# Two-part maxima and a new order in three attention loops, recurrent cells kept transposed, and node scores from the projection's weights

## The edit

It has three parts. In the attention loops maxima travel as two bf16 parts and no longer as three, TensorE takes the product of maxima first at each position and then scatter and query products tile by tile, the later stages lie one position further behind, and VectorE spreads the steps on running maxima otherwise over the round; the exponent has a bias of one that cancels up to rounding. The recurrent state is kept with features on the partitions: biases become per-partition operands of ScalarE and VectorE, weights are the stationary operands, and the second half of a chunk's VectorE work comes after the first half of the next chunk's. The node scores come out of the projection, from eight more columns of its weights, and the clearing of the accumulators moves beside the loading of weights.

```diff
...
-    W3 = 3 * heads
...
+    W2 = 2 * heads
...
-    SUBTRACT, WEIGH, ADD = 7, 8, 9
-    PEAK, SCATTER = 8, 10
...
+    SUBTRACT, WEIGH, ADD = 8, 9, 10
+    PEAK, SCATTER = 9, 11
...
+    AGAIN = 7
     EARLY = 4
-    LINKS = 18
+    LINKS = 12
...
+                        act.activation(below[:, q, :], diff[:, q, :], ACT.Relu, bias=k.ones[:, 0:1],
+                                       scale=-1.0).then_inc(s_below, 1)
...
+                                       below[:, q, :].unsqueeze(2), ACT.Exp, bias=k.ones[:, 0:1],
+                                       scale=-1.0).then_inc(s_exp[q], 1)
                 def position(r, b, q):
+                    if q == 2:
+                        factors(r - 2)
                     if q == 3:
                         fresh(r, b)
...
+                def query(r, q, u):
                     if here(r):
...
+                        tile_of, = loaded(pe, q_regs, q * GRP + u, 1)
+                        if u == 0:
+                            pe.wait_ge(s_hot[q], r * 16 + 16)
+                            pe.wait_ge(s_used[(q - 2) % RND], r + (2 if q >= 2 else 1))
...
+                def scatter(r, b, q, u):
...
+                        if u == 0:
+                            pe.wait_ge(s_wtd[q], r + 3)
+                            pe.wait_ge(s_wide, r + 2)
+                        pe.wait_ge(s_acc[u], r * RND + (q + 1))
+                        pe.matmul(k.psum[:, SUM_BANK + u, 0:FW], hot[:, b, q * GRP + u, :], wtd[:, q, u, :],
+                                  start=True, stop=True).then_inc(s_sum[u], 1)
                 def position(r, b, q):
                     if q == 0:
                         load_round(pe, q_regs, r, 0)
...
+                    tops(*back(r, b, q, PEAK))
+                    for u in range(GRP):
+                        scatter(*back(r, b, q, SCATTER), u)
+                        query(r, q, u)
                     if q == 1:
...
                         to_rows(r - 1, 1 - b)
...
                     if q == 2:
...
                         to_columns(r - 1)
...
                     if q == 3:
                         to_nodes(r - 1, 1 - b)
...
                             c.mark(dve.tensor_copy(high, tail[:, :, :]))
                         if step == 2:
-                            c.mark(dve.tensor_tensor(tail[:, :, :], tail[:, :, :], high, ALU.subtract))
...
-                            c.mark(dve.tensor_copy(mid, tail[:, :, :]))
...
-                            c.mark(dve.tensor_tensor(tail[:, :, :], tail[:, :, :], mid, ALU.subtract))
...
-                            dve.tensor_copy(low, tail[:, :, :]).then_inc(s_tail, 1)
+                            c.settle()
+                            dve.tensor_tensor(low, tail[:, :, :], high, ALU.subtract).then_inc(s_tail, 1)
...
+                        if step == 1:
                             c.settle()
...
-                            c.mark(dve.tensor_tensor(rest[:, :, :], now, high, ALU.subtract))
...
-                            c.mark(dve.tensor_copy(mid, rest[:, :, :]))
...
-                            c.mark(dve.tensor_tensor(rest[:, :, :], rest[:, :, :], mid, ALU.subtract))
...
-                            dve.tensor_copy(low, rest[:, :, :]).then_inc(s_p3, 1)
+                            dve.tensor_tensor(low, now, high, ALU.subtract).then_inc(s_p3, 1)
...
                     ra, _, qa = back(r, b, q, ADD)
                     rs, bs, qs = back(r, b, q, SUBTRACT)
                     late, other = r - 1, 1 - b
+                    summed(rs, qs)
+                    if q == 3:
+                        moved(late, other, 5)
+                    multiplied(r, q)
+                    if q == 3:
+                        moved(late, other, 6)
+                        split(late, other, 0)
+                    subtract(rs, bs, qs)
+                    if q == 3:
+                        split(late, other, 1)
+                    add(ra, qa, 0)
+                    weigh(*back(r, b, q, WEIGH))
+                    if q == 2:
+                        moved(late, other, 0)
+                    add(ra, qa, 1)
+                    if q == 2:
+                        moved(late, other, 1)
+                    scored(r, b, q)
                     if q == 1:
                         tails(late, 0)
                     if q == 2:
...
+                        moved(late, other, 2)
+                    add(ra, qa, 2)
                     if q == 1:
                         tails(late, 1)
                     if q == 2:
...
+                        moved(late, other, 3)
+                    add(ra, qa, 3)
+                    if q == 0:
+                        scan(late, other)
                     if q == 1:
                         tails(late, 2)
+                        rescale(r - 2)
+                        load_round(dve, add_regs, r, 2 - ADD)
                     if q == 2:
                         moved(late, other, 4)
...
+def linear_columns(nc, k, name, x_t, w, bias, dst):
...
+            @block.tensor
+            def _(pe):
+                for b, at, n in parts:
+                    pe.matmul(k.psum[:, b, 0:n], w, x_t[:, at:at + n], start=True, stop=True).then_inc(s_full, 1)
+            @block.scalar
+            def _(act):
+                for b, at, n in parts:
+                    act.wait_ge(s_full, b + 1)
+                    act.activation(dst[:, at:at + n], k.psum[:, b, 0:n], ACT.Identity, bias=bias)
...
+def add_transposed(nc, k, name, src, X):
...
+                for c, (a, n) in enumerate(parts):
...
+            @block.vector
+            def _(dve):
+                for c, (a, n) in enumerate(parts):
+                    dve.wait_ge(s_full, c + 1)
+                    to = flat(X[:, a:a + n, :])
+                    dve.tensor_tensor(to, to, k.psum[:, c, 0:n * P], ALU.add)
...
+                (bias[:, 0:3], W["b_ih"].rearrange("(a p) -> p a", p=P)),
...
         steps(nc, "ggn_b", lambda link, dve: link(
...
+            dve.tensor_tensor(bias[:, 0:2], bias[:, 0:2], bias[:, 3:5], ALU.add)))
+        transpose_all(nc, k, "ggn_xt", X, a_t)
+        linear_columns(nc, k, "ggn_lin", a_t, wt[:, 6, :], bias[:, 6:7], h_t)
         for r in range(rounds):
             n = f"ggn{r}"
...
             linear(nc, k, f"{n}_m", [h_t], [wm[:, r, :]], D, lambda a, m: M[:, a:a + m, :])
             dense_sum(nc, k, f"{n}_sum", r, rounds, M, stream, a_t)
...
+            gru(nc, k, n, h_t, a_t, wt, bias)
+        add_transposed(nc, k, "ggn_fin", h_t, X)
...
+                for c, at, m in parts:
...
                     if c >= 2:
...
+                        pe.wait_ge(s_n, c - 1)
+                    for gate in range(2):
+                        pe.matmul(k.psum[:, b0 + gate, 0:m], wt[:, gate, :], xa, start=True, stop=False)
+                        pe.matmul(k.psum[:, b0 + gate, 0:m], wt[:, 3 + gate, :], xh, start=False, stop=True)\
+                            .then_inc(s_mm, 1)
+                    pe.matmul(k.psum[:, b0 + 3, 0:m], wt[:, 5, :], xh, start=True, stop=True)
+                    pe.matmul(k.psum[:, b0 + 2, 0:m], wt[:, 2, :], xa, start=True, stop=True).then_inc(s_mm, 1)
...
             def _(act):
...
+                def gates(c, m):
+                    for gate in range(2):
+                        act.wait_ge(s_mm, 3 * c + gate + 1)
+                        if c >= 2:
+                            act.wait_ge(s_d, 3 * (c - 1))
+                        act.activation(g[:, c % 2, gate, 0:m], k.psum[:, 4 * (c % 2) + gate, 0:m], ACT.Sigmoid,
+                                       bias=bias[:, gate:gate + 1]).then_inc(s_rz, 1)
+                def bend(c, m):
                     act.wait_ge(s_n, c + 1)
...
+                    act.activation(t[:, c % 2, 0:m], t[:, c % 2, 0:m], ACT.Tanh, bias=bias[:, 2:3]).then_inc(s_tanh, 1)
+                for c, at, m in parts:
+                    gates(c, m)
+                    if c >= 1:
+                        bend(c - 1, parts[c - 1][2])
+                bend(parts[-1][0], parts[-1][2])
...
+                s_mul = ctx.enter_context(signal(nc, f"{n}_s_mul"))
+                def before(c, m):
+                    b0, tt = 4 * (c % 2), t[:, c % 2, 0:m]
+                    dve.wait_ge(s_rz, 2 * c + 2)
+                    dve.wait_ge(s_mm, 3 * c + 3)
+                    dve.scalar_tensor_tensor(tt, k.psum[:, b0 + 3, 0:m], bias[:, 5:6], g[:, c % 2, 0, 0:m],
+                                             ALU.add, ALU.mult).then_inc(s_mul, 1)
+                    dve.wait_ge(s_mul, c + 1)
+                    dve.tensor_tensor(tt, tt, k.psum[:, b0 + 2, 0:m], ALU.add).then_inc(s_n, 1)
+                def after(c, at, m):
+                    tt, uu, h = t[:, c % 2, 0:m], u[:, c % 2, 0:m], h_t[:, at:at + m]
                     dve.wait_ge(s_tanh, c + 1)
...
+                    ch.link(dve.tensor_tensor(uu, h, tt, ALU.subtract))
+                    ch.link(dve.tensor_tensor(uu, uu, g[:, c % 2, 1, 0:m], ALU.mult))
```

(134 more changed lines are left out.)

118 lines of the change are left out of this document (14 added, 104 removed).

## What the kernel has to compute

```python
# L0, twice: attention over edges, 8 heads
a = (kw * q_i).sum(-1) * pri[:, etype].T / SQRT_D
amax = jax.ops.segment_max(a, dst, num_segments=n)
ex = jnp.exp(a - amax[dst])
den = jax.ops.segment_sum(ex, dst, num_segments=n)
agg = jax.ops.segment_sum((ex / (den[dst] + 1e-16))[..., None] * m, dst, num_segments=n)
# L2
h = x @ lin_w.T + lin_b
for i in range(weight.shape[0]):
    agg = jax.ops.segment_sum((h @ weight[i])[src], dst, num_segments=n_nodes)
    gi = agg @ w_ih.T + b_ih
    gh = h @ w_hh.T + b_hh
    ir, iz, inn = jnp.split(gi, 3, axis=-1)
    hr, hz, hn = jnp.split(gh, 3, axis=-1)
    r = jax.nn.sigmoid(ir + hr)
    z = jax.nn.sigmoid(iz + hz)
    n = jnp.tanh(inn + r * hn)
    h = (1.0 - z) * n + z * h
# L3, first layer: 4 heads of 64
h = (x @ W).reshape(-1, H, C)
s_src = jnp.sum(h * a_src[None], axis=-1)
s_dst = jnp.sum(h * a_dst[None], axis=-1)
e = jax.nn.leaky_relu(s_src[src] + s_dst[dst], NEG_SLOPE)
m = jax.ops.segment_max(e, dst, num_segments=n_nodes)
w = jnp.exp(e - m[dst])
```

## The kernel as it stood

| | us |
|---|---|
| median of 3 runs (5830.4 to 5839.46) | 5832.32 |
| profiled execution | 5830.59 |
| its span | 5828.5 |
| busy, TensorE matmul | 3999.6 (69%) |
| busy, VectorE | 3694.1 (63%) |
| busy, ScalarE | 1376.7 (24%) |
| busy, GpSimd | 1350.2 (23%) |

### Profiler output for the unedited kernel

The page is one execution under the profiler, slowest core; times in us unless marked ns, Lnnn a source line. Parts: engine busy times, 40 slices in busy tenths (PEclk is TensorE's granted clock), DMA queues, the critical chain, the costliest instruction groups (busy, mean ns, idle before and its releaser), DMA issues. The chain is left out here.

```text
span 5828.5 us, 82178 instructions
## 1 busy us (share of the span) xinstructions
PE 3999.6 (69%) x20675; PEld 2550.7 (44%) x20676; DVE 3694.1 (63%) x7307; ACT 1376.7 (24%) x3133; POOL 1350.2 (23%) x1357
## 2 busy tenths in 40 slices
PE   2687688875775766478566663857898547775376
PEld 1344343332334555333455542434554335554365
DVE  8988876664446777644666666770311546667798
ACT  2520000111012333101222211320100134443255
POOL 1420000000007776000766610000000056662000
PEclk7975699898895666689565566988999756666678
DMA  0001201112135555004555522956466055553341
GB/s 4 0 0 66 123 22 45 65 82 91 42 148 178 171 169 150 6 28 164 170 148 153 151 55 75 318 176 234 156 235 225 4 157 156 155 154 95 118 127 50
DMA packets 338751, 679.47 MB, mean 117 GB/s; under 512 B 48636, under 2 KB 239485, under 8 KB 316029
## 3 DMA queue, kind: packets, MB, share of 16 engines
q1 hardware_dynamic: 278653, 512.76, 25.8%
q0 software_dynamic: 59904, 164.51, 10.6%
HBM read 510.36 MB, written 166.75 MB: 116 GB/s over the span
## 5 line engine op out<-in xcount | busy, mean ns | idle before, releaser
L1035 POOL DMA_INDIRECT g_e_got<-relation_table,g_e_idx x832 | 806.9, 970 | 1922.0 <-ACT g_e_idx L958 1707.3
L1035 POOL DMA_INDIRECT ga_e_got<-gat_table,ga_e_idx x416 | 423.4, 1018 | 1485.8 <-ACT ga_e_idx L958 1364.0
L1661 PE MATMUL psum<-adj_hot_s,adj_hot_d 128*128 128x512 f16 (+1 forms) x2912 | 617.7, 375 | 138.0 <-issue 86.6
L1135 PE MATMUL psum<-g_e_wtd,g_e_hot 128*128 128x136 f32 x1664 | 437.3, 424 | 159.8 <-DVE g_e_wtd L1312 135.2
L1661 PEld LDWEIGHTS psum<-adj_hot_s,adj_hot_d 128*128 128x128 f16 x2912 | 276.3, 102 | 480.0 <-issue 152.5
L1135 PEld LDWEIGHTS psum<-g_e_wtd,g_e_hot 128*128 128x128 f32 x1664 | 352.7, 290 | 215.7 <-DVE g_acc L1325 177.6
L1644 DVE TENSOR_SCALAR adj_hot_s<-adj_wide,adj_node 128x3200 f16<-128x3200 f16 x416 | 435.3, 1046 | 0.0
L1915 PE MATMUL psum<-ggn_adj_buf,ggn_M 128*128 128x512 f32 (+1 forms) x1050 | 403.7, 547 | 2.5 <-PEq L653 2.5
L1088 PE MATMUL psum<-g_q,g_e_hot_q 128*128 x2496 | 333.5, 288 | 74.9 <-issue 44.5
L1135 PE MATMUL psum<-ga_e_wtd,ga_e_hot 128*128 128x260 f32 x832 | 330.2, 569 | 67.4 <-DVE ga_e_wtd L1312 66.1
L1088 PEld LDWEIGHTS psum<-g_q,g_e_hot_q 128*128 128x128 bf16 x2496 | 267.0, 116 | 130.9 <-issue 83.2
(11 more groups left out here) (497 smaller groups left out, 7422.8 us busy)
## 6 DMA issues: line engine op xcount, KB each, us to landing
ggn_adj_buf<-adjacency_t SPq DMA_DIRECT2D x75, 1600.0 KB, 7.3
relation_table<-g_tab_out SPq DMA_DIRECT2D x50, 1024.0 KB, 3.8
adjacency<-adj_cum SPq DMA_DIRECT2D x25, 1600.0 KB, 5.2
gd_ring<-adjacency_t SPq DMA_DIRECT2D x125, 320.0 KB, 3.0
g_e_hot_q<-by_dst_gather SPq DMA_DIRECT2D x208, 128.0 KB, 2.9
g_e_hot<-by_dst_scatter SPq DMA_DIRECT2D x52, 512.0 KB
g_e_hot_p<-by_dst_gather SPq DMA_DIRECT2D x208, 128.0 KB, 2.9
nb_cum<-adjacency SPq DMA_DIRECT2D x25, 1024.0 KB, 13.0
```

The costliest lines, as they stand in the source:

```text
L1035: pool.indirect_dma_start(got[:, q, u, :], None, table[:, :], bass.IndirectOffsetOnAxis(ap=idx[:, q, u:u + 1], axis=0)).then_inc(s_got[q], 16)
L1135: pe.matmul(k.psum[:, SUM_BANK + u, 0:FW], hot[:, b, q * GRP + u, :], wtd[:, q, u, :], start=True, stop=True).then_inc(s_sum[u], 1)
L1661: last = pe.matmul(k.psum[:, b, 0:n], hot_d[:, q, :], hot_s[:, q, at:at + n], start=False, stop=False, skip_group_check=True)
```

## Expected

It took GpSimd's gather issue to bound the first loop and VectorE's five operations the recurrent chunks. Savings of 155 (attention loops) + 95 (recurrent cells) + 30 (node scores) = 280 us gave 5550 us, range 5460 to 5650.

## Measured

Change in run time: -4.1%.

The kernel takes 5595.43 us (5588.27 to 5602.9) where it took 5835.8 us: a ratio of 0.9589, with a 95% interval of 0.9572 to 0.9606. The profiled execution has a span of 5589.3 us, 239.2 us less than before, at a mean granted clock of 0.786 (0.763 before).

| stretch | before | after | saved |
|---|---|---|---|
| start to first gather | 1750.2 | 1754.6 | -4.4 |
| first loop, gathers | 557.1 | 530.8 | 26.3 |
| to the second loop | 470.4 | 465.7 | 4.7 |
| second loop, gathers | 615.1 | 529.1 | 86.0 |
| to the recurrent layer | 539.0 | 532.6 | 6.4 |

A forecast was written before the change was run, and what follows sets the result against it.

The forecast's parts named there:

- The gathers as the floor: Attention loops: GpSimd's sixteen gathers a round, 0.95 us plus 0.31 us each, about 20.2 us, are where the gain stops.
- What frees the loops: Attention loops: taking the maxima first and dropping the third bf16 part should remove VectorE's 2.28 us idle and six split operations.
- The first loop's size: First attention loop: from a round of 22.1 us, 1.9 us a round at most, some 40 us over 26 rounds.
- The second loop's size: Second attention loop: 25 us a round, part of its stall without a releaser in the trace; 75 us counted.
- way to a slower kernel: All three new loop bodies stall as the second does, interleaved queries come late; 5 us a round, 5950 us; slower 0.03.
- The third loop: Third attention loop: 23.9 us a round, TensorE busy 79%; expected 22.3 us a round, 40 us in all.
- The recurrent cells: Recurrent layer: a chunk falls from 8.15 to 3.8 us, five VectorE operations; with the transposition gone, 95 us for three rounds.
- The node scores: Node scores: four VectorE passes over 6,400 elements, 8.6 us each less fixed cost, leave the path; 30 us.

## Review

### Why the prediction was nearly right in sum, and where its terms missed

The forecast was 5550 us in a range of 5460 to 5650; measured were 5595 us, a saving of 240 us where 280 were counted. The main cause of the gain is that the attention loops fell by 124 us, to the pace at which GpSimd issues gathers in them; some 57 of these 124 us are instruction loading that the second loop no longer meets. The recurrent layer fell by 73 us, to the pace of TensorE, and the node scores gave 29 us; the other 13 us lie in small pieces between them. That the sum came so near is in part luck: the terms of the first loop, the third loop and the recurrent cells were 64 us too large together, while two thirds of the second loop's gain came from a cause that the forecast did not have and 13 us were not counted at all.

**The gathers as the floor: right.** The forecast set sixteen gathers a round, 20.2 us, as the end of the gain in the first loop, and it is the end in the second too. After the change a round takes 20.4 us in both loops, VectorE waits for gathered rows, and GpSimd pauses only its 0.30 us between gathers. With twelve gathers a round and all other work kept, these loops fell from 531 and 529 to 433 and 434 us. In the third loop, too, GpSimd never paused longer than 0.3 us.

**What frees the loops: half wrong.** The forecast wanted both the new order and the six operations that fall away with the third part of the maxima. With the third part put back in the new order, and clears ahead of the second and third loop that keep their bodies from being loaded again, the kernel took 5597.78 us, no different from the change, and its first two loops 533 us: the new order and lags alone bring them to within 4 us of where they are. What VectorE no longer does fell into time in which it waits anyway.

**The first loop's size: too large.** 40 us were counted from one round of 22.1 us; all 26 rounds before average 21.4 us (557.1 over 26), so 26 us were to be had.

**The second loop's size: near by luck (75 counted, 86 measured), the cause not seen.** The forecast counted a stall without releaser as a stall that the new order ends. For the greater part it was VectorE's loop body, loaded again in every pass because of where it lay, with VectorE standing 4.2 us at each return to the loop's head. In the kernel before, 56 instruction packets moved during the second loop and 6 during the first; with 64 tiny clears ahead of the second loop and nothing else changed, they fell to 9, the loop from 615.1 to 557.7 us and the kernel to 0.9894 of its time. So some 57 of the 86 us came from the body's size or place in the changed kernel (7 packets) and 29 us from the rest of the change. Which of size and place freed it wasn't tried. A short body is not needed: with the third part put back and 32 clears ahead, the body of this loop has 280 instructions from branch to branch, where it had 270 before and has 256 after, and the queue moved 8 packets. The Trainium skill, page "Runtime: NRT & Kernel Launch", section "Instruction fetch mechanics", says that a taken branch whose target lies outside the two pages at hand forces a fetch before execution goes on; the packets and the 57 us agree with it. The forecast's way to a slower kernel, that the new bodies stall as this one did, did not come true (6, 7 and 7 packets in the three loops), but it lay close by: two edits that lengthened the third loop's body brought it 57 packets each and cost it 32 and 50 us.

**The third loop: the term that missed most (40 counted, 11.5 measured).** The forecast set 22.3 us a round beside TensorE's share of 79%, without working it out, and counted from one stretch at 23.9 us a round; all 26 rounds before average 23.3 us, so 15 of the 40 us were not there to be had. The round came to 22.9 us, which is sixteen gathers at 1.127 and 0.30 us. Gathers that overlap VectorE's weighting of 128x1024, the multiplication of gathered messages by their weights, last 1.60 us in the mean (116 of 416), the others 0.95 us, and 83 gathers were over 1.2 us where 50 were before: in the new order more of them collide. With that weighting in quarters, and the loop placed so that it isn't loaded again, no gather was over 1.21 us and the loop took 580.2 us; with quarters and without the placement it was loaded again, and took 629.8 us. The Trainium skill, page "SBUF — State Buffer", section "Who interferes with whom", says that a VectorE instruction with two inputs in SBUF contends with a GpSimd instruction that reads SBUF; both inputs of the weighting lie there, the gather reads its indices there, and a gather of 1.96 us beside others of 0.95 us agrees.

So taking the collisions away gave 14 us, though no run had the clears without the quarters, and below them lies a limit at 22.3 us a round, the number of the forecast; but it is not TensorE alone that sets it, as TensorE itself waits 87 us in 400 for the weighting there. VectorE waits for exponents and GpSimd for indices, both from ScalarE, and which link of this chain ends it is not settled.

**The recurrent cells: 95 counted, 73 measured.** The forecast priced a chunk by VectorE alone, five operations, 3.8 us. TensorE was left out of the bound: six products of 512 float32 columns start 0.86 us after each other (at 4012.15 and 4013.01 us, say, at a granted clock of 1.00, which is 2.4 GHz), 5.15 us a chunk, and VectorE waits 1.62 us of it. Behind the last product the round ends with what the last two chunks still need on ScalarE and VectorE: TensorE stands 7.38 us before it goes on to the next round's products. From the end of one dense sum to the start of the next the time fell from 71.2 to 49.1 us, 22 us a round, where 32 were counted.

**The node scores: right.** 30 us were counted, for four passes of VectorE at 8.6 us less a fixed cost; they took 6.8 us each, 27.4 us together, and are gone. From the recurrent layer's norm to the first gather 94.5 us became 65.3. The clearing of the accumulators takes 5.5 us of VectorE before and after alike.

### What to carry to other kernels

When a loop's waits are reordered away, the next engine's bare issue rate is the new round: count it first, and count every engine's own work in a round, as TensorE's products in the cells, and not only that of the engine that was busiest before. A stall at a loop's head without a releaser is to be compared with the instruction queue's packets in that stretch; a few clears ahead of the loop show whether it is placement, and every edit to a loop body moves what lies behind it. Average a loop over all its rounds before pricing one.

### What the runs showed of the hardware

Two things were not expected. The same loop took 557.1 and 615.1 us in two places of one program, and a shift of VectorE's program alone made the second 557.7 us; in the changed kernel two edits that lengthened the third loop's body, the third part of the maxima put back and the weighting cut in quarters, brought the packets back (57 in each), and 40 clears ahead of the loop took them away again, for 617.8 against 585.8 us and 629.8 against 580.2 us. And a gather that GpSimd issues while VectorE multiplies two tiles out of SBUF lasted up to 1.98 us and not 0.95, until the multiplication was cut into pieces.
